# The last layer's output product, norms, router and scatter in one block by groups, its expert rows read and gathered by groups; the latent attention's norms moved into its block

### What does this kernel compute?

```python
x = ln(x + L0_attn(x))                     # 16 heads, causal, RMS norm ahead of it
x = ln(x + L0_xattn(x, ctx, ctx))          # cross attention to ctx
x = ln(x + L0_ffn(x))                      # latent attention, then top-4 of 16 experts
x = ln(x + L1_attn(x))                     # rotary attention
x = ln(x + L1_xattn(x, ctx, mask))         # below
x = ln(x + L1_ffn(x))                      # below

# L0_ffn, its first part
xn = rmsnorm(x, ln1_w)                     # then q, k, v, causal softmax, and o_w
hid = x + attn(xn)
# L1_xattn, its last part
delta = rs * (attn_out @ Wo.T + bo)        # rs is clipped to 0..0.3
return layernorm(delta) * gamma + beta
# L1_ffn: top-1 of 8 experts, at most 200 tokens each, in token order
gates = softmax(x @ w_gate); e = argmax(gates); place = tokens before it with the same e
out = gates[e] * (gelu(x @ w1[e]) @ w2[e]) if place < 200 else 0
```

### What was edited?

- Latent attention: the LayerNorm behind the cross attention, the RMS norm and the turn to features are done inside the attention's block, by groups of 4 sequences. The weights are loaded there in four parts, one for each 4 heads, ahead of the DRAM fill and the small loads.
- Last layer, first block: output product by sequence, the two norms by groups (factors on VectorE, scaling on ScalarE, gamma and the sum on GpSimd), turn, router, top-1, scatter. beta is added to X and the DRAM rows are zeroed during the cross attention. Weights of four experts, instead of two, have a place, and their loads start with the block.
- Last layer, second block: rows are read back by expert, each expert is turned just before it is used, gathers, last norm and store go by pieces of 4, 4, 4, 2 and 2 sequences.

```diff
-def latent_attention(c, name, A, XT, K, w, scale):
+def latent_attention(c, name, X, A, XT, K, w, scale, needed_later, a):
...
+        def seqs(g):
+            return slice(g * GB, (g + 1) * GB)
+        def turn_bank(g, ch):
+            return (SB if g < 2 else TB)[:, 2 * (g % 2) + ch, :]
         with nc.Block() as block:
+            @block.sync
+            def _(sp):
+                sp.dma_start(nw[:, :], a["L0l_nw"]).then_inc(nw_in, 16)
+                for u in range(HQ):
+                    cols = slice(4 * u * P, 4 * (u + 1) * P)
+                    for k in ("wv", "wq", "wk"):
+                        sp.dma_start(w[k][:, :, cols], a["L0l_" + k][:, :, cols]).then_inc(w_in[u], 16)
+                    sp.dma_start(w["wo"][:, 4 * u:4 * u + 4, :], a["L0l_wo"][:, 4 * u:4 * u + 4, :]
+                                 ).then_inc(w_in[u], 16)
+                c.clear_retired(sp)
+                for dst, src, landed in needed_later:
+                    sp.dma_start(dst, src).then_inc(landed, 16)
...
             def _(pool):
+                pool.wait_ge(x_done, B)
+                pool.tensor_copy(A[:, :, :], X[:, :, :]).then_inc(copied, 1)
...
+                def turn_features(g):
+                    pe.wait_ge(xn_done, GB * (g + 1))
+                    if g >= 2:
+                        pe.wait_ge(v_taken, GB)
+                    for ch in range(DC):
+                        for j in range(GB):
+                            last = pe.transpose(turn_bank(g, ch)[:, j * T:(j + 1) * T],
+                                                xn[:, g * GB + j, ch * P:(ch + 1) * P], K["ident"][0:T, 0:T])
+                        last.then_inc(x_turned, 1)
...
                 def values(g, u, before):
+                    pe.wait_ge(w_in[u], 64)
                     pe.wait_ge(xg_ready, g + 1)
...
+                turn_features(0)
                 values(0, 0, None)
+                turn_features(1)
+                pe.wait_ge(xt_sb, 2 * DC)
                 project(0, 0, range(8))
+                turn_features(2)
+                turn_features(3)
                 scores(0, 0)
+                pe.wait_ge(xt_sb, G * DC)
                 with pe.Fori(0, G - 1) as g:
...
+                spread_root(0)
+                size_root(0)
+                even_out(0)
+                act.wait_ge(nw_in, 16)
+                take_features(0)
                 take_group(0)
+                spread_root(1)
+                spread_root(2)
+                size_root(1)
+                even_out(1)
+                spread_root(3)
+                size_root(2)
+                even_out(2)
+                size_root(3)
+                even_out(3)
+                take_features(1)
                 take_values(0, 0, range(GB))
                 take_projections(0, 0, range(8))
+                take_features(2)
+                take_features(3)
...
+                def normalize(g):
+                    dve.wait_ge(have_sd, g + 1)
+                    link(dve.reciprocal(rstd[:, seqs(g), :], rstd[:, seqs(g), :]))
+                    link(dve.tensor_tensor(ms[:, seqs(g), :], mv[:, seqs(g), 1:2], rstd[:, seqs(g), :], ALU.mult))
+                    link(dve.tensor_tensor(ms[:, seqs(g), :], ms[:, seqs(g), :], rstd[:, seqs(g), :], ALU.mult))
+                    dve.tensor_scalar(ms[:, seqs(g), :], ms[:, seqs(g), :], 1e-6, None,
+                                      ALU.add).then_inc(have_ms, 1)
+                    for b in range(g * GB, (g + 1) * GB):
+                        dve.tensor_scalar(X[:, b, :], X[:, b, :], mv[:, b, 0:1], rstd[:, b, :], ALU.subtract,
+                                          ALU.mult).then_inc(x_done, 1)
+                    dve.wait_ge(have_rms, g + 1)
+                    dve.reciprocal(ms[:, seqs(g), :], ms[:, seqs(g), :]).then_inc(ms_ready, 1)
+                spread(0)
+                normalize(0)
+                spread(1)
+                spread(2)
+                normalize(1)
+                spread(3)
+                normalize(2)
+                normalize(3)
...
-            w, started = later_weights(c, s2, a, "L0l_", {"wq": [P, DC, H * P], "wk": [P, DC, H * P],
...
+            w = {k: c.sb(s2, k, shape) for k, shape in {"wq": [P, DC, H * P], "wk": [P, DC, H * P],
+                                                        "wv": [P, DC, H * P], "wo": [P, H, D]}.items()}
+            padded, small = (c.sem("padded"), 16), (c.sem("small"), 16 * 9)
+            needed_later = [(a["m_in"], a["k_pad_rows"], padded[0])] + [(dst, src, small[0]) for dst, src in (
...
-            features_first(c, "lan", X, XT, K["ident"], rms=True, weight=nw[:, :], copy=A)
-            end_load(c, started)
-            latent_attention(c, "laa", A, XT, K, w, (P + 64) ** -0.5)
+                (w0["ids"][:, :, :], a["k_ids"]), (w0["tri"][:, :], a["k_tri"]), (w0["ones"][:, :], a["k_all"]))]
+            latent_attention(c, "laa", X, A, XT, K, w, (P + 64) ** -0.5, needed_later, a)
+            c.release_retired()
...
+                    if b == 2:
+                        sp.dma_start(a["s_in"], a["k_zero_rows"]).then_inc(rows_clear, 16)
+                sp.wait_ge(rows_clear, 16)
...
+            def _(pool):
+                pool.tensor_tensor(X[:, :, :], X[:, :, :], over_seqs(beta[:, :]), ALU.add)
...
+def dispatched_experts(c, name, X, A, v, K, a, out):
...
+        w1, w2 = c.sb(s, "w1", [P, WRING, DC, F1]), c.sb(s, "w2", [P, WRING, F1 // P, D])
...
-        cleared = clear_rows(c, name + "z", zeros, a)
-        features_first(c, name + "t", X, XT, K["ident"])
-        route_top1(c, name + "r", X, XT, K, w, gatew, slot, a)
-        w_in = first_experts(c, name + "w", w1, w2, a)
-        scatter_tokens(c, name + "s", X, slot, cleared, a)
-        Y = zeros
-        c.stage = name + "y"
-        load(c, name + "d", [(Y[:, :, :], a["s_in"].rearrange("(b t) d -> t b d", t=T))])
-        features_first(c, name + "u", Y, XT, K["ident"])
-        expert_pairs(c, name + "e", XT, w1, w2, w_in, a)
-        gather_tokens(c, name + "g", X, Y, slot, gatew, a)
...
+        w_in = [c.sem(f"w_in{i}") for i in range(WRING)]
+        placed = c.sem("placed")
+        output_and_route(c, name + "r", X, A, v, K, w1, w2, w_in, gatew, slot, placed, a)
+        c.release_retired()
+        experts_and_norm(c, name + "e", X, K, w1, w2, w_in, gatew, slot, placed, a, out)
...
+            @block.sync
+            def _(sp):
+                for i in range(WRING):
+                    load_expert(sp, w1, w2, i, w_in, a)
+                c.clear_retired(sp)
...
+                    link(pool.tensor_tensor(A[:, b, :], A[:, b, :], v["gamma"][:, :], ALU.mult))
+                    pool.tensor_tensor(X[:, b, :], X[:, b, :], A[:, b, :], ALU.add).then_inc(summed, 1)
+                pool.wait_ge(slots, 1)
+                for b in range(B):
+                    pool.indirect_dma_start(
+                        out=a["s_in"], out_offset=bass.IndirectOffsetOnAxis(ap=slot[:, b:b + 1], axis=0),
+                        in_=X[:, b, :], in_offset=None, bounds_check=N - 1, oob_is_err=False).then_inc(placed, 16)
             @block.tensor
             def _(pe):
-                router_logits(pe, LG, XT, w["gate"], E1, logits)
+                def turn_a(b):
...
+                                            K["ident"][0:T, 0:T])
+                    last.then_inc(a_turned, 1)
...
...
+                    if g >= 1:
+                        pe.wait_ge(xt_sb, DC * g)
+                    for ch in range(DC):
+                        for j in range(GB):
...
+                        last.then_inc(x_turned, 1)
+                def router(g):
+                    pe.wait_ge(xt_sb, DC * (g + 1))
+                    for b in range(g * GB, (g + 1) * GB):
+                        for ch in range(DC):
+                            last = pe.matmul(LG[0:T, b * E1:(b + 1) * E1], XT[:, ch, b * T:(b + 1) * T],
+                                             v["gate"][:, ch, :], start=(ch == 0), stop=(ch == DC - 1))
+                    last.then_inc(logits, 1)
+                turn_a(0)
...
+                for g in range(G):
+                    turn_x(g)
+                    router(g)
                 pe.wait_ge(picked, 1)
-                ones = pick[:, :, :].rearrange("t b e -> t (b e)")
...
-                pe.matmul(CB[0:T, 0:B * E1], w["tri"][:, :], ones, start=True, stop=True)
-                pe.matmul(TB[0:T, 0:B * E1], w["all"][:, :], ones, start=True, stop=True).then_inc(counted, 1)
+                pe.matmul(CB[0:T, 0:B * E1], v["tri"][:, :], chosen[:, :, :].rearrange("t b e -> t (b e)"),
...
+                                     v["all"][:, :], chosen[:, b:b + 1, :].to_broadcast([T, n, E1]), start=False,
+                                     stop=(b == B - 2), skip_group_check=True)
+                last.then_inc(counted, 1)
             @block.scalar
             def _(act):
...
+                for b in range(B):
+                    take_a(b)
```

(266 more changed lines are left out.)

300 lines of the change are left out of this document (156 added, 144 removed).

### What did one profiled run look like?

One profiled execution on the slowest core, in us unless ns is written; L12 is line 12 of the kernel. 1 busy time (PEld: TensorE's weight loads), 2 busy tenths in 40 slices (PEclk: granted clock), 3 DMA queues, 4 the chain that ended last, 5 costly groups with the idle time before them and its releaser, 6 DMA issues. The chain is left out here.

```text
span 3156.6 us, 71887 instructions
## 1 busy us (share of the span) xinstructions
PE 2546.1 (81%) x28841; PEld 1733.1 (55%) x28841; DVE 1558.9 (49%) x3088; ACT 1300.1 (41%) x1972; POOL 681.4 (22%) x794
## 2 busy tenths in 40 slices
PE   5939999999927999998459917859999999982391
PEld 4625666666624666665337715635666666662281
DVE  4757888888832222222514455733444444456102
ACT  3525777777723333332102204524555555550120
POOL 1334444444400101010363324500000000000202
PEclk9967999999968999998679968969999999996596
DMA  1018777777641000000422330011011110100341
GB/s 44 1 38 205 200 200 200 200 200 200 178 151 69 1 0 0 0 0 0 139 83 91 100 98 19 1 40 59 25 42 42 42 42 26 38 2 7 107 175 43
DMA packets 85616, 245.42 MB, mean 78 GB/s; under 512 B 17439, under 2 KB 35284, under 8 KB 80436
## 3 DMA queue, kind: packets, MB, share of 16 engines
q1 hardware_dynamic: 75109, 224.68, 24.8%
q0 software_dynamic: 9264, 17.78, 1.8%
q10 hardware_dynamic: 1050, 0.19, 0.0%
HBM read 146.05 MB, written 30.26 MB: 56 GB/s over the span
## 5 line engine op out<-in xcount | busy, mean ns | idle before, releaser
L1217 DVE TENSOR_REDUCE xa_mx<-xa_SB 100x1 f32<-100x482 f32 (+1 forms) x768 | 487.7, 656 | 107.0 <-PE xa_SB L1031 72.7
L1982 ACT ACTIVATE xa_Pb<-xa_ST 128x800 f32<-128x800 f32 x384 | 300.8, 835 | 301.3 <-PE xa_ST L1915 301.3
L1168 ACT ACTIVATE xa_Pb<-xa_ST 128x600 f32<-128x600 f32 x512 | 335.4, 670 | 128.5 <-PE xa_ST L1063 94.1
L1031 PE MATMUL xa_SB<-xa_KS,xa_QS 96*100 96x482 bf16 (+1 forms) x768 | 299.5, 391 | 3.7 <-DMA xa_KS<-xa_kp 2.1
L2008 DVE TENSOR_TENSOR xa_V<-xa_PV,xa1k_bv 128x256 f32<-128x256 f32 x192 | 81.5, 424 | 343.4 <-PE xa_PV L1899 343.4
L1059 PE MATMUL xa_ST<-xa_QS,xa_KS 99*128 99x100 bf16 x3072 | 237.2, 210 | 2.1 <-ACT xa_QS L1160 0.9
L2018 DVE TENSOR_SCALAR xa_Pb<-xa_Pb,xa1k_hi 128x800 f32<-128x800 f32 x384 | 226.3, 629 | 11.6 <-ACT xa_Pb L1982 10.6
L1080 PE MATMUL xa_OB<-xa_Pb,xa_V 128*17 128x100 f32 x6144 | 207.2, 253 | 3.6 <-DMA xa_V<-in_ctxV 3.3
L1899 PE MATMUL xa_PV<-xa1k_wv,xa_cx 128*128 128x256 f32 x768 | 207.4, 392 | 3.1 <-DVE xa_V L2008 3.1
L2199 POOL DMA_INDIRECT s_in<-all_X,ff1w_slot x16 | 15.9, 993 | 885.9 <-PEq L2194 881.3
L1059 PEld LDWEIGHTS xa_ST<-xa_QS,xa_KS 99*128 99x128 bf16 x3072 | 176.5, 99 | 49.7 <-issue 21.3
(11 more groups left out here) (389 smaller groups left out, 4520.7 us busy)
## 6 DMA issues: line engine op xcount, KB each, us to landing
xa_KS<-xa_kp SPq DMA_DIRECT2D x384, 192.0 KB, 3.5
xa_V<-in_ctxV SPq DMA_DIRECT2D x64, 408.0 KB, 5.3
xa_kf<-in_ctxT SPq DMA_DIRECT2D x32, 768.0 KB, 5.4
xa_cx<-in_ctxT SPq DMA_DIRECT2D x16, 1536.0 KB, 6.8
ff1w_w<-in_L1f_w SPq DMA_DIRECT2D x16, 1024.0 KB, 6.9
m_in<-in_k_pad_rows SPq DMA_DIRECT2D x1, 8385.0 KB, 29.6
moe_xr<-m_in SPq DMA_DIRECT2D x65, 129.0 KB, 2.1
moew_wgu<-in_L0m_wgu SPq DMA_DIRECT2D x1, 5632.0 KB
```

Source lines behind the costliest of these rows:

```text
L1031: last = pe.matmul(SB[0:T, k % 2, 0:hi - lo], QS[0:STK, q, j, :], KS[0:STK, q, j, lo:hi], start=True, stop=(part < 2), skip_group_check=True)
L1168: act.activation(Pb[:, half, j, :].rearrange("k (c t) -> k c t", c=2), ST[0:KB, k % 2, :, 0:3 * T], ACT.Exp, scale=HD ** -0.5).then_inc(S[ ...
L1217: dve.tensor_reduce(mx3[:, q % 2, j, part:part + 1], SB[0:T, k % 2, 0:CUTS[part + 1] - CUTS[part]], AX_X, ALU.max).then_inc(S["maxed"], 1)
L1982: act.activation(Pb[:, n % 2, :, i, :], ST[:, :, 2 * T * i:2 * T * (i + 1)], ACT.Exp, scale=HD ** -0.5).then_inc(exp_done, 1)
```

### How long did it take before?

| what | value |
|---|---|
| time, median of 3 runs | 3159.33 us (3151.74 to 3161.95) |
| the profiled execution's own time | 3158.45 us |
| its span in the trace | 3156.6 us |
| mean granted TensorE clock, share of full speed | 0.899 |
| TensorE matmul busy | 2546.1 us, 81% |
| VectorE busy | 1558.9 us, 49% |
| ScalarE busy | 1300.1 us, 41% |
| GpSimd busy | 681.4 us, 22% |
| bytes moved by DMA | 245.42 MB |

### Faster or slower?

New time over old: 0.9525, so faster.

| what | before | after |
|---|---|---|
| time, median | 3160.64 us (3151.74 to 3164.26, 4 runs) | 3009.89 us (3006.23 to 3010.94, 4 runs) |
| ratio, 95% interval | | 0.9525 (0.9503 to 0.9547) |
| span of the profiled execution | 3156.6 us | 3009.1 us |
| mean granted TensorE clock | 0.899 | 0.918 |
| VectorE, ScalarE, GpSimd busy | 1558.9, 1300.1, 681.4 us | 1521.0, 1329.6, 717.6 us |

The account below looks back on a forecast made before the run. The prediction took blocks waiting for one another, no engine, as the bound. Savings of 63 us into the latent attention and 92 in the last layer, together 155, took 3159 to 3004 us, range 2982 to 3032.

Parts of the forecast that it names:

- The entry of the latent attention: Last cross-attention work to the latent attention's first score maximum: 105.05 us before, estimated 42, saving 63.
- the way to the first expert product: Last layer, slots to first expert product: 48 us before, estimated 30, since reading rows by expert ends a wait.
- the experts: Last layer, first expert product to last copy: 99.6 us before, bound by TensorE, estimated 105 with eight turns inside.
- the way to the slots: Last layer, attention end to slots: 101 us before, estimated 50 when pipelined by groups.
- loads off the path: Into the latent attention: clearing and loads leave the path, part of the 63 us saving there.
- Norms by groups: Into the latent attention: whole-array norms leave the path; the norm by groups stays, about 20 us on VectorE.
- a likely slow stage: Last layer, attention end to slots: GpSimd's 32 small products might limit the pipeline, estimated at 50 us.
- the end behind their last copy: Last expert copy to span end: 64 us before, estimated 36, with norm and store following piece by piece.
- The way to the other side: Finer waits lower TensorE's clock, experts double to about 200 us, other losses return 60: about 3165 us; slower 0.02.

### Why was the prediction right, and where its sum was not?

The forecast was 3004 us with a range of 2982 to 3032; 3009.89 us was measured. The places and the main reasons were right. That the sum came so close is partly luck: its two largest savings rest on estimates of 42 and 50 us, and misses of both signs cancel. The entry of the latent attention, the way to the first expert product and the experts were together 6.5 us shorter than forecast, the way to the slots 7.8 us longer.

**The main cause.** The time fell because engines stopped waiting for whole blocks at three places: 66.9 us at the entry of the latent attention, 62.7 us between the last attention's end and the first expert product (43.4 to the slots, the DRAM rows that tokens are sent to, and 19.3 from there), and 27.8 us behind the experts. The experts themselves took 3.7 us longer. Runs that put one thing back showed 76.0 of these 157.4 us. With the DRAM fill ahead of the weights the entry took 26.3 us longer and the kernel 3034.69 us; with each norm step done for all sequences before the next, the way to the slots took 24.5 us longer and the kernel 3029.41 us; with gathers, norm and store in one piece the end took 25.2 us longer and the kernel 3031.14 us. The rest is read from the rows.

- **The entry of the latent attention (to its first score maximum) was forecast at 42 us and took 38.2, from 105.1.** Of the two reasons named, loads off the path is shown by runs: in the kernel before with only the place of fill and small loads changed, the stage took 67.7 us, 37.4 less; in the changed kernel with only the fill put first it took 64.4, 26.3 more. Norms by groups share the other 29.5 us with the block ends and the weights in four parts, which were not run apart. In the kernel before, one issue of a small load took 20.20 us, the issues ran to 957 us, and VectorE's norm began as their block ended, at 957.87:

```profile
916.53 20.20 SPq L233 DMA_DIRECT2D moe_upto<-in_L0m_upto  x1
...
957.87 5.33 DVE L109 BATCH_NORM_STATS2 lan_st<-all_X 100x6 f32<-100x256 f32 x16 [51.69 <-PEq L229]
```

  In the changed kernel one such issue still takes 22.29 us and holds nobody up. That weights wait for a fill issued ahead of them is shown by the 29.7 us that TensorE waited for them in the run with the fill first. The Trainium skill's "DMA: Bandwidth & Descriptors", in "Queues, rings and completion order", says that each DMA engine takes up descriptors in the order of its ring; by that a load issued behind the fill starts behind it, and the trace agrees with these 29.7 us.
- **The way from attention's end to the slots was forecast at 50 us and took 57.8: this term of the sum was mis-sized by 7.8.** Overlap by groups is 24.5 us of the gain (82.3 us with each norm step done for all groups in turn). GpSimd, which the forecast named as a likely slow stage, ended its 32 products at 2820.4 us, 20 before the slots. Behind it the last group waited for ScalarE's order. The changed kernel's timeline:

```profile
2821.42 0.17 DVE L2409 TENSOR_SCALAR ff1r_sc<-ff1r_mv 100x4 f32<-100x4 f32 x1
...
2825.16 0.51 ACT L2348 ACTIVATE ff1r_XT<-ff1r_FB 128x400 f32<-128x400 f32 x1 [1.72 <-PE ff1r_FB L2285]
2825.82 0.51 ACT L2348 ACTIVATE ff1r_XT<-ff1r_FB 128x400 f32<-128x400 f32 x1 [0.16 <-PE ff1r_FB L2285]
2826.22 0.20 ACT L2337 ACTIVATE ff1r_sc<-ff1r_sc 100x4 f32<-100x4 f32 x1
```

  The last variance was ready at 2821.6, and its root began at 2826.2, after ScalarE's copies of the group before, which waited for TensorE: 4.6 us. TensorE's granted clock was 0.94 up to 2811 us and 0.52 from there to 2834, close to the lower of its two levels (1.2 GHz); TensorE had waited 4.83 us ahead of the first of the router's 64 products. They took 11.3 us, against 8.5 in the kernel before at a clock of 0.65. These 4.6 and 2.8 us come near the 7.8; that they make it was read from the traces and not tried.
- **From the slots to the first expert product 30 us were forecast and 29.1 measured; for the experts 105 and 103.3; for the end behind their last copy 36 and 36.0.** In the first of these the two traces show where 19.3 us went. First the issue that reads the rows back and TensorE's first turn of them in the kernel before, then in the changed kernel:

```profile
2972.66 0.32 SPq L216 DMA_DIRECT2D ff1w_zeros<-s_in  x1
...
2986.51 5.38 PE L192 MATMUL ff1u_banks<-all_ident,ff1w_zeros 100*128 100x100 f32 x32 [49.03 <-PEq L212]
```

```profile
2864.98 4.20 SPq L2497 DMA_DIRECT2D ff1e_R<-s_in  x8
...
2868.05 0.93 PE L2533 MATMUL ff1e_TX<-all_ident,ff1e_R 100*128 100x100 f32 x4 [28.80 <-DMA ff1e_R<-s_in]
```

  From one to the other 13.8 us became 3.1, and from the first turn to the first expert product 6.8 us, for all rows, became 1.8; the rest is ends of blocks. The gathers cost 17.3 us, as before (17.1). With gathers, norm and store in one piece the end took 61.2 us, so the pieces make 25.2 of its 27.8 us.
- **One term was missing: what the moved loads cost where they went.** The forecast took them off the path at nothing, and the stretch between the latent attention's first score maximum and the last cross attention's end took 1853.4 us instead of 1845.6. Of the 7.8 us, 5.9 lie in the block ahead of the last cross attention, which now issues six more small loads while all engines wait: from its first issue to the first context load 29.0 us, 23.2 before. With those six issued inside the cross attention it took 23.4 us; the kernel then took 3005.24 us, which is not clear of the noise around 3009.89. The six issues are 2.3 us of this. Another 3.0 are slower products for that attention's queries, and in the run with the norm steps in turn, which has the six loads in place, these were as fast as before (25.85 us in all), so that the loads cause them is not shown. 153.7 us were gained in the stages forecast, for 155; with the 7.8 lost and 1.6 gained ahead of them, the span fell by 147.5 us. The 1.6 is within scatter: the stretch up to the latent attention, which no edit touched, took from 885.4 to 897.1 us in the seven profiled kernels.
- **The way to the other side did not come.** By it the finer waits would have dropped TensorE's clock and doubled the experts' time. The experts' granted clock was 0.97, and their second products took 7.07 us for 32 in either kernel; only the first expert's first 32 were slower, 7.30 us for 5.68. The clock fell in the router instead, at the price above.

Open is why these query products took 14.0 us in three of the four profiled kernels with the six loads and 11.0 in the fourth, after pauses of the same length.

### What carries over to other kernels?

A block that only issues loads holds every engine for its issues: 2.3 us for six of them here, but behind a large transfer 20.20 us for a single one. So issue what is needed last inside a block that has long work of its own. Where a norm, a gather or a store goes over many rows, cut it by groups across engines and check what the last group waits for. When loads are moved off one path, add up what they cost in the block that takes them in.

### What did the hardware show that was not expected?

**Some small VectorE instructions stretched while GpSimd worked.** Scalings of 4 numbers a partition took 0.23 us with GpSimd idle and up to 0.79 us beside its products of 0.73 us; additions of 256 numbers that read PSUM stayed at 0.42, and reciprocals of 4 numbers at 0.18 or less. Instructions by tile (least, median, most ns; first and last start), of the changed kernel, where GpSimd works from 2794.17 on:

```profile
L2391 DVE TENSOR_SCALAR ff1r_sc<-ff1r_mv,ff1r_rs x4: 229/531/711, 2791.8 to 2810.2; 100x4 f32<-100x4 f32 x4
```

and of the run with each norm step done for all groups in turn, where GpSimd starts at 2796.31, between the two lines' last starts:

```profile
L2375 DVE TENSOR_SCALAR ff1r_sc<-ff1r_mv,ff1r_rs x4: 229/229/230, 2793.2 to 2794.8; 100x4 f32<-100x4 f32 x4
...
L2381 DVE TENSOR_SCALAR ff1r_sc<-ff1r_sc,ff1r_rs x4: 230/362/787, 2795.2 to 2797.4; 100x4 f32<-100x4 f32 x4
```

The Trainium skill's "SBUF — State Buffer", in "SBUF: two separate sides", says that VectorE and GpSimd share a pair of ports; for a VectorE instruction in a two-port mode, or one with two SBUF inputs against a GpSimd instruction that reads SBUF, whichever engine starts first holds the pair for its whole instruction while the other is blocked. The trace agrees for the scalings: the added time, up to 0.56 us, is below the length of one GpSimd product. The reciprocals show that not every small instruction is held.

**TensorE's clock after a pause.** Stretches of the kernel before and of the changed kernel with the same products for the last cross attention's queries, the granted clock (PEclk) third from the end:

```profile
2112.50:2117.00 4.50, 4.45 (x14) 2.59 (x15) 2.07 (x5) 1.40 (x3) 0.00 (x0) 1.00 0.00 0
```

```profile
2047.90:2052.50 4.60, 4.53 (x7) 2.52 (x8) 0.78 (x3) 1.26 (x2) 0.00 (x0) 0.50 0.00 0
```

Before, after 24.3 us without a product and the turn's 5.0 us, the clock was at its upper level, 2.4 GHz; in the changed kernel, after 26.6 us and 5.6, it was at the lower, 1.2 GHz, and the products took 14.0 us instead of 11.0. In the run with the norm steps in turn they took 11.0 after 26.6 us, so the pause's length alone does not decide it.
